# Graph attention tiles in quarter steps, with the spread matrix built on VectorE

## What was changed

Six things: TensorE issues the sums of a batch two tiles at a time behind each of the four fronts, where it issued four tiles behind the second and the third; ScalarE evicts them in the same quarters and takes the exponential and the copies at other places of the step; the spread matrix is no longer built on ScalarE in two passes, relu(1 - |node - partition|), but on VectorE in one comparison, behind the flags' product of the step before; the tile `other` and the semaphore `distance_built` go; and TensorE loads the eight block numbers of a batch into registers without asserting that they lie in range.

```diff
--- before.py
+++ after.py
@@ -1595,7 +1595,6 @@
     states_stored = [sem(f"states_stored{k}") for k in range(2)]
     to_dve, to_pe, to_act, to_pool, tail, used_rows = (sem("to_dve"), sem("to_pe"), sem("to_act"), sem("to_pool"),
                                                        sem("tail"), sem("used_rows"))
-    distance_built = sem("distance_built")
     ends_turned, joined, share_chain, argued_chain = sem("ends_turned"), sem("joined"), sem("share_chain"), sem("argued_chain")
     got = g.dma_counts[0:6]
     ends_got, firsts_got, firsts_stored = g.dma_counts[6], g.dma_counts[7], g.dma_counts[8]
@@ -1616,7 +1615,6 @@
         stack = sb("stack", [30, 2, B * P], BF16)
         flags = sb("flags", [B * H, 2, 2, P + 1])
         score = sb("score", [P, 2, B, H])
-        other = sb("other", [P, 1])
         flat = lambda tile: tile[:].rearrange("p b f -> p (b f)")
         cur, new, spare = flat(g.cur), flat(g.new), g.edge_flat[:]
         state = cur[:, 0:2 * B * W].rearrange("p (s t f) -> p s t f", s=2, t=B)
@@ -1755,11 +1753,12 @@
                         end = pe.transpose(ps_b[:, P + B * H * a:P + B * H * (a + 1)], back64[:, a, :], g.ident[0:B * H, 0:B * H])
                     end.then_inc(back_turned, 1)
 
-                def sums(k):
-
-                    pe.wait_ge(weighed, k + 1)
-                    pe.wait_ge(hot_built, k + 1)
-                    for t in range(4 * k, 4 * k + 4):
+                def sums(k, half):
+
+                    if half == 0:
+                        pe.wait_ge(weighed, k + 1)
+                        pe.wait_ge(hot_built, k + 1)
+                    for t in range(4 * k + 2 * half, 4 * k + 2 * half + 2):
                         if t >= 2:
                             pe.wait_ge(evicted, t - 1)
                         pe.matmul(ps_sum[:, t % 2, 0:W], hot[:, k % 4, t % 4, :], part[:, k % PARTS, t % 4, :],
@@ -1769,22 +1768,17 @@
                 for s in range(BATCHES + 3):
                     if s < BATCHES:
                         _, blocks = nc.values_load_multi_w_load_instructions(
-                            g.tile_block[0:1, B * s:B * (s + 1)], engines=[mybir.EngineType.PE], min_val=0, max_val=NB - 1)
-                        front(PAIRS * s, blocks)
-                    if 1 <= s <= BATCHES:
-                        turn_scores(s - 1)
-                    if s < BATCHES:
-                        front(PAIRS * s + 1, blocks)
-                    if s >= 3:
-                        sums(QUADS * (s - 3))
-                    if s < BATCHES:
-                        front(PAIRS * s + 2, blocks)
-                    if 1 <= s <= BATCHES:
-                        turn_back(s - 1)
-                    if s >= 3:
-                        sums(QUADS * (s - 3) + 1)
-                    if s < BATCHES:
-                        front(PAIRS * s + 3, blocks)
+                            g.tile_block[0:1, B * s:B * (s + 1)], engines=[mybir.EngineType.PE], min_val=0, max_val=NB - 1,
+                            skip_runtime_bounds_check_because="a count of 24 comparisons")
+                    for j in range(PAIRS):
+                        if s < BATCHES:
+                            front(PAIRS * s + j, blocks)
+                        if j == 0 and 1 <= s <= BATCHES:
+                            turn_scores(s - 1)
+                        if j == 2 and 1 <= s <= BATCHES:
+                            turn_back(s - 1)
+                        if s >= 3:
+                            sums(QUADS * (s - 3) + j // 2, j % 2)
 
                 pe.wait_ge(ends_got.sem, ends_got.at(64))
                 pe.wait_ge(parts_in, QUADS * BATCHES)
@@ -1842,46 +1836,25 @@
                         act.copy(part[:, k % PARTS, :, D:W].rearrange("p t (a h) -> p a t h", a=2),
                                  both[:, :, 4 * (k % 2):4 * (k % 2) + 4, :]).then_inc(parts_in, 1)
 
-                def evict(k):
-
-                    for t in range(4 * k, 4 * k + 4):
+                def evict(k, half):
+
+                    for t in range(4 * k + 2 * half, 4 * k + 2 * half + 2):
                         act.wait_ge(summed, t + 1)
                         i = t // B
                         if i >= 2 and t % B == 0:
                             act.wait_ge(states_stored[i % 2], 16 * (i // 2))
                         act.copy(state[:, i % 2, t % B, :], ps_sum[:, t % 2, 0:W]).then_inc(evicted, 1)
 
-                def build_spread(i):
-
-                    act.wait_ge(nodes_in[i % 2], 16 * (i // 2 + 1))
-                    if i >= 2:
-                        act.wait_ge(expanded, PAIRS * (i - 1))
-                    act.activation(spread[:, i % 2, :], nodes[:, i % 2, :], ACT.Abs, bias=other[:, 0:1], scale=1.0)\
-                       .then_inc(distance_built, 1)
-                    act.wait_ge(distance_built, i + 1)
-                    act.activation(spread[:, i % 2, :], spread[:, i % 2, :], ACT.Relu, bias=g.ones[:, 0:1], scale=-1.0)\
-                       .then_inc(spread_built, 1)
-
-                build_spread(0)
                 for s in range(BATCHES + 3):
-                    if s < BATCHES:
-                        positive(PAIRS * s)
-                    if s < BATCHES:
-                        positive(PAIRS * s + 1)
-                    if s >= 3:
-                        evict(QUADS * (s - 3))
-                    if 1 <= s <= BATCHES:
-                        raise_scores(s - 1)
-                    if s + 1 < BATCHES:
-                        build_spread(s + 1)
-                    if s < BATCHES:
-                        positive(PAIRS * s + 2)
-                    if 1 <= s <= BATCHES:
-                        send_parts(s - 1)
-                    if s >= 3:
-                        evict(QUADS * (s - 3) + 1)
-                    if s < BATCHES:
-                        positive(PAIRS * s + 3)
+                    for j in range(PAIRS):
+                        if s < BATCHES:
+                            positive(PAIRS * s + j)
+                        if j == 1 and 1 <= s <= BATCHES:
+                            raise_scores(s - 1)
+                        if j == 3 and 1 <= s <= BATCHES:
+                            send_parts(s - 1)
+                        if s >= 3:
+                            evict(QUADS * (s - 3) + j // 2, j % 2)
 
                 act.wait_ge(ends_turned, 1)
                 for k in range(2):
@@ -1899,11 +1872,18 @@
             @block.vector
             def _(dve):
                 dve.memset(renc[:].rearrange("p s t (h l) -> p (s t h) l", h=H)[:, :, HD:L], 1.0).then_inc(ready, 1)
-                dve.tensor_scalar(other[:], g.part_index[:], -1.0, None, ALU.mult)
                 dve.memset(stack[:], 1.0).then_inc(ready, 1)
                 dve.memset(flags[:, :, :, P:P + 1], -BIG).then_inc(ready, 1)
                 dve.tensor_tensor(x[:], x[:], bias.unsqueeze(1).broadcast_to([P, NB, D]), ALU.add).then_inc(ready, 1)
                 dve.wait_ge(ready, 4)
+
+                def build_spread(i):
+
+                    dve.wait_ge(nodes_in[i % 2], 16 * (i // 2 + 1))
+                    if i >= 2:
+                        dve.wait_ge(expanded, PAIRS * (i - 1))
+                    dve.tensor_scalar(spread[:, i % 2, :], nodes[:, i % 2, :], g.part_index[:, 0:1], None, ALU.is_equal)\
+                       .then_inc(spread_built, 1)
 
                 def product(p):
 
@@ -1975,6 +1955,7 @@
                     dve.tensor_tensor(hot[:, k % 4, :, :], g.tile_node[:, 4 * k:4 * k + 4].unsqueeze(2).broadcast_to([P, 4, P]),
                                       g.ramp[:].unsqueeze(1).broadcast_to([P, 4, P]), ALU.is_equal).then_inc(hot_built, 1)
 
+                build_spread(0)
                 for s in range(BATCHES + 2):
                     new, last, old = s < BATCHES, 1 <= s <= BATCHES, s >= 2
                     if last:
@@ -1993,6 +1974,8 @@
                         reduce_quad(QUADS * s)
                     if last:
                         cut_tops(s - 1)
+                    if s + 1 < BATCHES:
+                        build_spread(s + 1)
                     if old:
                         weigh(QUADS * (s - 2))
                     if new:

```

## What the kernel has to compute

```python
def _L1_gnn_ref(x, W, a_src, a_dst, edge_W, edge_b, bias, edge_attr, edge_index):
    ...
    h = (x @ W.T).reshape(n, H, D)                       # 3125 nodes, 8 heads of 32
    src, dst = (edge_index[0], edge_index[1])            # 50000 edges, sorted by dst
    h_src = h[src]
    h_dst = h[dst]
    alpha = jnp.einsum('ehd,hd->eh', h_src, a_src) + jnp.einsum('ehd,hd->eh', h_dst, a_dst)
    enc = jax.nn.relu(edge_attr @ edge_W.T + edge_b).reshape(-1, H, D)
    alpha = alpha + jnp.sum(enc * h_dst, axis=-1)
    alpha = jnp.where(alpha >= 0, alpha, 0.2 * alpha)
    amax = jax.ops.segment_max(alpha, dst, num_segments=n)
    ex = jnp.exp(alpha - amax[dst])
    denom = jax.ops.segment_sum(ex, dst, num_segments=n)
    attn = ex / jnp.maximum(denom[dst], 1e-10)
    out = jax.ops.segment_sum(h_src * attn[..., None], dst, num_segments=n)
    return out.reshape(n, H * D) + bias

def reference(x, src, dst, edge_attr_3, ...):
    x = x + _L0_gnn_ref(_layernorm(x), src, dst, ...)          # three max-pooling layers
    x = x + _L0_ffn_ref(_layernorm(x)[None], ...)[0]           # mixture of 8 experts, 2 a token
    x = x + _L1_gnn_ref(_layernorm(x), ..., edge_attr_3, edge_index)   # the attention
    x = x + _L1_ffn_ref(_layernorm(x)[None], ...)[0]           # mixture of 16 experts, 2 a token
    return x
```

## Where the time went without the edit

| | before |
|---|---|
| median of three runs | 3709.45 us (3707.36 to 3711.07) |
| the profiled execution, its own time | 3708.07 us |
| its span | 3706.2 us |
| busy in the span: PE, DVE, ACT, POOL | 51%, 44%, 24%, 53% |
| first and last start of the expansion matmul (L1738) | 2427.2 and 3105.0 us |
| nodes of a batch (`sb_att_nodes`), 256 KB, issue to landing, median | 6.7 us |
| store of a batch (`dram_head_states`), 1088 KB, issue to landing, median | 5.6 us |
| granted TensorE clock from 2500 to 3100 us | 0.97 to 0.98 of full speed |

### Profiler output for the unedited kernel

One profiled execution on the slowest core, in us unless ns is written; L12 is line 12 of the kernel. 1 busy time (PEld: TensorE's weight loads), 2 busy tenths in 40 slices (PEclk: granted clock), 3 DMA queues, 4 the chain that ended last, 5 costly groups with the idle time before them and its releaser, 6 DMA issues. The chain is left out here.

```text
span 3706.2 us, 37124 instructions
## 1 busy us (share of the span) xinstructions
PE 1883.8 (51%) x10027; PEld 1422.3 (38%) x10027; DVE 1637.2 (44%) x3580; ACT 907.0 (24%) x2406; POOL 1982.6 (53%) x2054
## 2 busy tenths in 40 slices
PE   3440004900003620000459999468888887259995
PEld 3220003400002310000359999334444443149995
DVE  4334444333335543333830000567777775442223
ACT  2113431100001200000313333245555554111110
POOL 2777775777776777776402222065555653313331
PEclk9655556555556655555669999779999998569997
DMA  4666664576664476665131232366666664224434
GB/s 113 200 210 204 202 209 163 192 224 204 209 202 149 154 249 209 204 201 190 62 114 36 81 105 81 107 176 199 201 200 192 206 200 149 78 97 151 132 99 129
DMA packets 260181, 600.57 MB, mean 162 GB/s; under 512 B 54528, under 2 KB 147037, under 8 KB 259663
## 3 DMA queue, kind: packets, MB, share of 16 engines
q0 software_dynamic: 94688, 260.18, 24.6%
q1 hardware_dynamic: 140348, 313.51, 23.4%
q10 hardware_dynamic: 25011, 25.36, 2.8%
HBM read 341.66 MB, written 258.21 MB: 162 GB/s over the span
## 5 line engine op out<-in xcount | busy, mean ns | idle before, releaser
L1297 POOL DMA_INDIRECT sb_layer_state<-dram_table,sb_src_at x1176 | 1151.2, 979 | 441.1 <-issue 440.8
L1335 DVE SCALAR_TENSOR_TENSOR sb_layer_state<-sb_layer_state,sb_keep_neg 128x256 f32<-128x256 f32 x1173 | 569.8, 486 | 920.0 <-DMA sb_layer_state<-dram_table,sb_src_at 843.1
L1690 POOL DMA_INDIRECT sb_att_at_src<-dram_head_table,sb_tile_src x416 | 416.5, 1001 | 353.0 <-issue 192.0
L2386 PEld LDWEIGHTS ps_L_ffn_h<-sb_new,sb_L_ffn_w_in 128*128 128x128 f32 x3840 | 450.1, 193 | 9.6 <-issue 1.9
L2386 PE MATMUL ps_L_ffn_h<-sb_new,sb_L_ffn_w_in 128*128 128x128 f32 x3840 | 451.3, 276 | 2.4 <-ACT sb_new L2430 2.4
L1434 PE MATMUL ps_layer_y<-sb_ident,sb_layer_state 128*128 128x128 f32 x6 | 2.1, 448 | 838.1 <-DVE sb_layer_state L1335 838.1
L2536 POOL DMA_INDIRECT dram_L_ffn_rows_out<-sb_new,sb_L_ffn_place x120 | 118.4, 987 | 492.9 <-DVE sb_new L2483 282.0
L2398 PE MATMUL ps_L_ffn_o<-sb_L_ffn_w_out,sb_new 128*128 128x256 f32 x1408 | 323.4, 379 | 0.0
L1434 PEld LDWEIGHTS ps_layer_y<-sb_ident,sb_layer_state 128*128 128x128 f32 x6 | 0.9, 203 | 839.1 <-DVE sb_layer_state L1335 839.1
L1765 PE MATMUL ps_att_sum<-sb_new,sb_cur 128*128 128x272 f32 x832 | 248.5, 423 | 55.5 <-ACT sb_cur L1852 54.2
L1287 ACT COPY sb_layer_x_t<-ps_layer_x 128x256 f32<-128x256 f32 x75 | 27.9, 373 | 995.8 <-PE ps_layer_x L1447 995.8
(11 more groups left out here) (395 smaller groups left out, 2940.8 us busy)
## 6 DMA issues: line engine op xcount, KB each, us to landing
dram_states<-sb_layer_state SPq DMA_DIRECT2D x165, 896.0 KB, 4.4
dram_head_states<-sb_cur SPq DMA_DIRECT2D x52, 1088.0 KB, 5.6
sb_L_ffn_w_in<-in_L_ffn_w_dram SPq DMA_DIRECT2D x38, 512.0 KB
sb_layer_state<-dram_table,sb_src_at POOLq DMA_INDIRECT x1176, 3.1
sb_att_nodes<-dram_tile_nodes SPq DMA_DIRECT2D x52, 256.0 KB, 6.7
sb_L_ffn_w_in<-in_L_ffn_W_dram SPq DMA_DIRECT2D x11, 1024.0 KB
sb_L_ffn_w_out<-in_L_ffn_W_dram SPq DMA_DIRECT2D x11, 1024.0 KB
sb_L_ffn_w_out<-in_L_ffn_w_dram SPq DMA_DIRECT2D x19, 512.0 KB
```

Of the source, the lines that this page charges most:

```text
L1297: pool.indirect_dma_start(out=state[:, c % U, :], out_offset=None, in_=table, in_offset=bass.IndirectOffsetOnAxis(ap=g.src_at[:, c:c + 1], ...
L1335: dve.scalar_tensor_tensor(out=state[:, c % U, :], in0=state[:, (c - 1) % U, :], scalar=g.keep_neg[:, c:c + 1], in1=state[:, c % U, :], op ...
L1690: pool.indirect_dma_start(out=at_src[:, t % SLOTS, :], out_offset=None, in_=table, in_offset=bass.IndirectOffsetOnAxis(ap=g.tile_src[:, t: ...
L2386: last = pe.matmul(ps_h[:, s, (j * HC + c) * P:(j * HC + c + 1) * P], w_in[:, k, j, half, c * P:(c + 1) * P], row_t[:, s, half * P:(half + ...
```

## Expected

The prediction saw no full engine but a path alternating between VectorE and ScalarE, VectorE carrying most work. 2.0 + 0.3 - 0.95 = 1.35 us a step, 52 times, gave 70 us: 3640 us, range 3618 to 3680.

## On the chip

The edit saved 0.71% of the run time.

The changed kernel takes 3683.38 us (median of four runs, 3674.62 to 3685.74) against 3708.4 us before (the three runs of the table above and a fourth): a ratio of 0.9929, 95% interval 0.991 to 0.9947. That is 25 us faster, where 70 us were forecast. The profiled execution is the fastest of the four, 3674.62 us, so the traces, compared with each other, show somewhat more gain (33 us) than the medians.

The account below looks back on a forecast made before the run.

Parts of the forecast that it names:

- VectorE's wait of 2.0 us a step before its third product: Attention loop: 98.0 us in 48 waits at the product, 2.0 each, claimed to go when ScalarE loses 2.3 us a step.
- TensorE stops waiting for evictions between its sums: Attention loop, TensorE: two sums a quarter fit the two banks, so waits for evictions between them end; no separate size.
- The comparison costs 0.95 us: VectorE, each step: one added comparison over 1024 columns, estimated at 0.95 us, between 0.85 and 1.54 by columns.
- An undisturbed step of 11.7 us: Attention loop: step forecast to fall from about 13.0 to 11.7 us, against about 11.1 of VectorE work.
- The gathers, at 7.8 us a step, keep room: GpSimd in the attention loop: gathers busy 403.1 us, about 7.8 us a step, claimed to leave room at 11.7.
- 0.3 us a step of the waits on the expansion matmul gained: VectorE, attention loop: of 0.75 us a step waiting on the expansion matmul, 0.3 counted gained, first two sums coming earlier.
- The nodes' load behind the store may keep the step above 11.4 us: Close second limit: last eviction releases the store, nodes load behind it, 6.7 us from issue to landing, now gating VectorE.

## Review

### Why the prediction was wrong

The main cause of the missing 45 us: the gathers on GpSimd no longer ran far enough ahead. With half of them left out the changed kernel takes 3631.29 us, against 3683.38 us with all; with all of them at half their bytes it takes 3703.23 us. So it is how many gathers GpSimd has to issue, and when, that costs, not the bytes that they bring. A gather that comes late costs little by itself (1.1 to 1.9 us); it costs 4.4 to 4.8 us when it ends just behind the issue of a batch's 1088 KB store, since its rows then land after 5.3 to 5.7 us in place of about 1.9 (in the profiled execution, which is the fastest of four). That last part is read from the traces; no run removed or moved the store.

- **VectorE's wait of 2.0 us a step before its third product, whose relu queued on ScalarE behind the two passes that built the spread matrix, goes with the passes.** Right: it is zero in the trace after. It takes the comparison on VectorE to do so; with the quarters alone the wait stayed, at 2.3 us a time, and the kernel took 3720.07 us.
- **TensorE stops waiting for evictions between its sums.** Right: 105.1 us of such waits before its weight loads, from 2450 to 3100 us, and none after. What this gave by itself was not measured.
- **The comparison costs 0.95 us.** It took 0.77 us in the mean; the cost was set a little too high.
- **An undisturbed step of 11.7 us.** Right: 11.5 to 11.7 us, partly because two errors offset each other, 0.2 us too much for the comparison's cost, and 0.2 us too much gained on the wait for the expansion (it went from 0.65 to 0.58 us, where 0.3 were counted). But the mean step is 12.5 us.
- **The gathers, at 7.8 us a step, keep room.** This is the step that failed. The 7.8 us were GpSimd's busy time per step. The 0.30 us that stand between any two gathers belong to its need, which makes it 10.4 us; and a gather does not get through while VectorE weighs or compares. In the kernel before this cost 12.5 us over 600 us, since GpSimd was waiting for the weighing anyway; when the step became shorter and the comparison stood directly ahead of the weighing, it cost 83.5 us, and the need was 11.8 us a step. The last gather of a batch, which had ended 8.5 us or more before its rows were used, now ends 4.6 us before in the median, at times just behind the store. VectorE waits for rows in six steps of the profiled execution, 18.1 us in all, 13.8 of them behind the store.
- **0.3 us a step of the waits on the expansion matmul gained.** Wrong by its sign: they grew from 36.7 us to 57.5 us, 0.74 to 1.16 us a step. The two sums ahead of the second expansion make the second product wait 0.58 us at the full clock and up to 2.8 us at half of it, and the clock is at half oftener (0.92 in the mean of the loop, before 0.96), because TensorE sits idle when VectorE waits for rows. With half the gathers, the two sums moved ahead of the scores' transposition gave 25 us (3631.29 to 3606.35 us). With all the gathers they gave nothing (3683.26 us).
- **The nodes' load behind the store may keep the step above 11.4 us.** It was named, and in the changed kernel it is small: 8.5 us in all in twelve steps. The kernel with rows at half their bytes, in which this wait is gone, isn't faster. With the quarters alone it is large: ScalarE waits 53.9 us in 500 for the nodes.

The two parts of the change are worth something only together: with the comparison alone the kernel took 1.0006 times the time before (0.9996 to 1.0016), with the quarters and the unchecked loads alone 1.0032 times (1.0019 to 1.0045), with both 0.9929 times. What the unchecked register loads give by themselves was not measured. Left open is also how much of the missing gain a store moved away from the last gather would give back, and why the kernel with half the bytes puts its last gather just behind the store 14 times and the changed one three times. In the changed kernel some steps are made longer by the nodes, and in these GpSimd catches up; that this is the reason is only argued.

The Trainium skill, page "SBUF — State Buffer", section "Who interferes with whom", says that GpSimd reaches SBUF through a pair of ports that it shares with VectorE, and that a VectorE instruction in a mode that uses both ports, or with two inputs in SBUF against a GpSimd instruction that reads SBUF, holds this pair until it ends. The trace agrees: the weighing and the `hot` comparison (two SBUF inputs; a gather reads its row numbers from SBUF) and the spread comparison (one input) hold a gather up, to 2.05, 1.6 and 1.52 us; the product, with one input in PSUM, and the reduction leave it at 0.95 us as a rule. That the spread comparison ran in a mode with both ports is inferred from its 0.74 us for 1024 columns, where the weighing takes 1.21. In two points this case differs from the section, and the measurement decides. It says that a `tensor_tensor` did not stall a DMA in its probe; here 104 of the 134 long gathers end with one. And it says that whoever issues first keeps the pair for its whole instruction; here a gather that had begun 0.26 us or more before a `hot` comparison left that at its 0.66 to 0.68 us.

### What to carry to other kernels

Before a wait on one engine is counted as gained, add up for every other engine what it needs for one step of the loop: busy time, the gaps between its instructions, and what another engine's work adds to them. An engine with 2.5 us of room in 13 can be the limit at 11.5, and the room goes faster when work is moved to VectorE beside GpSimd's gathers. Look also at what stands next to a transfer in time: a small one issued 0.6 us behind a store of 1 MB landed 3.5 us later than one issued ahead of it. In an in-order queue, put work whose inputs are long ready ahead of the instruction that waits, not between it and the work that the waiter's neighbour needs next; but look for the next limit first, since here that alone gave nothing.

### What the runs showed of the hardware

An indirect gather of 128 rows on GpSimd takes 0.95 us and has 0.30 us to the next. With 136 or 272 numbers in a row this time is the same. If it is issued while VectorE weighs the rows (128x1024, 1.21 us), compares for `hot` (128x512, 0.67 us) or compares for the spread matrix (128x1024, 0.74 us), it ends 0.95 us after that operation does, to within 0.15 us; if two of them stand directly behind each other it waits for both, 2.87 us in all. In the changed kernel 43 gathers that began 0.03 to 0.12 us before a `hot` comparison were held up as well (1.5 to 1.6 us), and 40 that began 0.26 us or more before one were not (0.94 to 0.95 us). The spread comparison took 0.74 us, but 0.81 to 0.95 us in the ten cases in which a gather had begun 0.5 to 0.65 us before it; the mean of all is 0.77 us.

How long the rows of a gather took to land went with the distance from the store of a batch, 1088 KB, and the loads issued right behind it. In the changed kernel and the one with half the bytes, the last gather of a batch mostly ended 8 us or more behind the issue of the last store, and landed 1.6 to 2 us later as a rule. In the kernel before it ended 5 to 7 us behind the store, and landed 2.5 to 4.8 us later. In four kernels (the changed one, those with the sums moved and with half the bytes, and the one with the comparison alone) 35 such gathers ended 0.6 to 1.9 us behind the store's issue, and all landed 4.7 to 6.4 us later. That the store is the reason is read from this order; no run changed it.

In the 6 us in which VectorE waited 4.66 us for rows and TensorE was busy for 0.07 us, TensorE's granted clock was 0.82 in the mean. In the 4 us behind them, with TensorE busy throughout, it was 0.50, and four sums took 2.04 us in place of 1.12.
